# Halved deviations in the norms, forward banks used twice, 14 paired blocks and a later product copy in a two-layer metaformer kernel

## The chip, the cores and the metric

The kernel runs on one core of one Trainium2 chip. The metric is device microseconds of one execution. Before the change the median of 3 runs is 3682.4 us (3674.45 to 3685.53). One more execution was profiled: it took 3680.45 us, of which the profile's span covers 3678.4 us.

## The reference

An image batch `x` of 4 x 56 x 56 tokens of 128 channels passes two layers. Cut to what matters:

```python
x = x + _L0_conv_ref(_ln_c(x), ...)      # neighbourhood attention, 4 heads, 7x7 keys
t = _to_tokens(x)                        # 4 x 3136 x 128
t = t + _L0_ffn_ref(_ln_t(t), ...)       # spectral filters by FFT, 16 filters, gated experts
x = _from_tokens(t, x)
x = x + _L1_conv_ref(_ln_c(x), ...)      # Wself x + row sums + column sums
t = _to_tokens(x)
t = t + _L1_ffn_ref(_ln_t(t), ...)       # batch norm, then a recurrence over 3136 steps:
                                         #   y_t = sigmoid(Wx_t + y_(t-1) V^T)

def _ln_t(v, axis=-1, eps=1e-5):
    m = jnp.mean(v, axis=-1, keepdims=True)
    s = jnp.var(v, axis=-1, keepdims=True)
    return (v - m) / jnp.sqrt(s + eps)
```

`_ln_c` is the same with eps 1e-6. So there are four norms over the 128 channels, one ahead of each block.

## The kernel before, in words

Channels lie on the 128 partitions; `X` (the running sum) and `N` (the normed copy) are 128 x 12544. Each engine has its own instruction list, written out by hand in this order, and semaphores join the lists. Nothing is scheduled by a planner.

**Norm.** 28 chunks of 448 columns are taken four at a time, so a norm has 7 rounds, and there are 4 norms. A round: TensorE computes the four means by a matmul with `mean_w` (`means`, L571); VectorE subtracts them (`centre`, L1138); ScalarE squares (L916); TensorE sums the squares of the four chunks into the four 32-row quarters of bank 4, the same value in all 32 rows of a quarter (`variances`, L577); ScalarE takes the root (`deviations`, L921, 128x448); VectorE the reciprocal (`invert`, L1143, 128x448); TensorE spreads each quarter back to 128 rows with `spread_w` (`spread`, L586, three banks for four chunks, so the fourth waits for the first `scale`); VectorE multiplies (`scale`, L1149). VectorE's order is invert, centre of the next round, scale. TensorE's is variances, means of the next round, spread.

**Forward transforms.** 17 transforms (the filters as number 0, then 16 slices of tokens) go through TensorE (`turn_tokens` L724, `transform` L736), ScalarE (`keep_tokens` L990, `keep_part` L998), VectorE (`halve`, L1240 to L1244, five operations) and GpSimd (`unfold`, L459 to L465, then a store to `u_freq_d` at L473, with two buffers). The halves 0 and 1 of a transform lie in banks 0 and 1, the halves 2 and 3 in banks 2 and 3, the turned tokens in banks 4 to 7. Between the transforms VectorE prepares the expert matrices. SP's queue then moves the matrices to `m_rows` (L330) and the filters to `V_st` (25 small DMAs, L339 to L346). `M_st` is copied out of `m_rows` in 8 pieces, 6 on VectorE (`turn_matrices`, L1307, after transforms 11 to 16) and 2 on ScalarE (L1011); each piece first waits for all of `m_rows` and `V_st`.

**Frequency loop.** 49 chunks of 16 frequencies. For chunk c, TensorE forms 16 blocks of 8 output channels (`form`, from `V_c` and `M_st`) and applies them (`apply`, from `G` and `E_st`). While chunk c is applied, chunk c+1 is formed, in groups of blocks `GROUPS` (3, 3, 3, 3, 2, 2): form the group, apply the group. Blocks 0 to 11 (`HALVES = 12`) are paired: per channel one matmul of 54 rows x 64 columns on rows 0 to 53 and one on rows 64 to 117 (L758). Blocks 12 to 15 use one matmul of 118 rows x 128 columns per channel (L763). ScalarE (L1022) and VectorE (L1342) each copy a bank per block to `G`. The product of chunk c-2 is copied by ScalarE (`keep_product`, L1032) behind block 1. SP stores it (L359) and only then loads the next frequencies (`u_in` L350, `twist` L352), from which GpSimd makes `E_st` (`windows`, L488 to L502) and `V_c` (`cut_filters`, L480).

**Recurrence.** 3136 steps. Each has eight small matmuls (L868), a sigmoid of four columns on ScalarE (L1071), and, beside the sigmoid, four matmuls whose result nobody reads (L877), with `spread_w` read as 16-bit numbers for both operands (`filler`).

## Time and profile before

| | us |
|---|---|
| median of 3 runs | 3682.4 |
| lowest, highest | 3674.45, 3685.53 |
| the profiled execution | 3680.45 |
| its span | 3678.4 |
| TensorE busy | 3282.8 |
| TensorE weight loads busy | 1792.4 |
| VectorE busy | 1485.9 |
| ScalarE busy | 1570.1 |
| GpSimd busy | 579.8 |

PE is TensorE's matmul, PEld its weight load, DVE VectorE, ACT ScalarE, POOL GpSimd, SP the engine that issues most DMAs (SPq its queue). The stages follow each other in the span: loads and norm 0 to about 122 us, attention to about 735, norm 1 to 800.5, forward transforms and the first chunk to 975, the frequency loop to 1616, the inverse transforms to 1750, norm 2, the line sums and norm 3 to 1941, the batch norm to 1977, the recurrence to the end. The clock that TensorE was granted has two levels, 1.2 and 2.4 GHz; a row of a stretch shows it as a share of the higher.

### The profile page before, as it was taken

What the parts mean: (1) busy time and instruction counts of PE and PEld (TensorE: products, weight loads), DVE (VectorE), ACT (ScalarE), POOL (GpSimd) and SP (SyncE); (2) the same over time, 40 slices, a digit from 0 to 9 for tenths busy, and PEclk for the clock granted to TensorE, in tenths of its full rate; (3) what the DMA queues carried; (4) which work ended last, traced back from release to release, by engine and by line L of the source; (5) the groups of instructions that cost most, each with busy time, mean ns of one, the idle gap of its engine ahead of it and who ended that gap; (6) DMA issues with size and microseconds to landing.
All of it is one profiled execution on the core that took longest, in us unless ns stands there. A gap on an engine that the chain in (4) does not pass through costs nothing.

```text
span 3678.4 us, 165894 instructions
## 1 busy us (share of the span) xinstructions
PE 3282.8 (89%) x68861; PEld 1792.4 (49%) x68861; DVE 1485.9 (40%) x3484; ACT 1570.1 (43%) x5660; POOL 579.8 (16%) x738
## 2 busy tenths in 40 slices
PE   5999999987799999988887888888888888888888
PEld 3455555534588888878333333333333333333333
DVE  5767676685677777759782000000000000000000
ACT  3566575632466666643224333333333333333333
POOL 1011010126644444420010000000000000000000
PEclk8999999998799999989999999999999999999999
DMA  5000000035222222244000000000000000000000
GB/s 99 7 13 9 20 2 20 4 123 164 72 41 41 42 42 42 42 108 143 0 0 3 4 4 4 4 4 4 4 4 4 4 4 4 4 4 4 4 4 5
DMA packets 191634, 101.59 MB, mean 28 GB/s; under 512 B 127792, under 2 KB 179444, under 8 KB 189118
## 3 DMA queue, kind: packets, MB, share of 16 engines
q1 hardware_dynamic: 188584, 85.96, 9.9%
q0 software_dynamic: 2896, 13.64, 1.1%
q8 instruction: 89, 1.46, 0.2%
q14 instruction: 65, 0.53, 0.0%
HBM read 56.67 MB, written 42.14 MB: 27 GB/s over the span
## 4 chain that ended last, share of the span: by engine, by line
PE 48%; ACT 15%; issue 7%; DVE 4%; POOL 1%; DMA 0%; DVEq 0%; SPq 0%; ACTq 0%; POOLq 0%
PE bank L868 24%; ACT WORK L1071 14%; PE bank L780 11%; PE bank L758 4%; PE bank L763 3%; PE bank L571 1%; PE bank L813 1%; PE bank L852 1%; PE bank L860 1%; PE bank L586 1%; DVE N L1138 1%; PE bank L845 0%; PE bank L577 0%; DVE y_half L1356 0%; DVE y_half L1357 0%
## 5 line engine op out<-in xcount | busy, mean ns | idle before, releaser
L877 PE MATMUL bank<-spread_w 128*32 128x512 f16 x11656 | 1157.5, 377 | 0.0
L868 PEld LDWEIGHTS bank<-WORK,WT 128*32 128x32 f32 x25088 | 494.7, 108 | 1117.3 <-ACT WORK L1071 1116.8
L1071 ACT ACTIVATE WORK<-bank 128x4 f32<-128x4 f32 x3136 | 545.0, 174 | 1150.9 <-PE bank L868 1150.9
L868 PE MATMUL bank<-WORK,WT 128*32 128x4 f32 x25088 | 769.9, 183 | 181.3 <-ACT WORK L1071 8.3
L1447 DVE COPY WORK<-bank 112x128 f32<-112x128 f32 x112 | 32.7, 292 | 1619.4 <-PE bank L860 1619.4
L1342 DVE COPY G<-bank 128x512 f32<-128x512 f32 x784 | 496.2, 685 | 164.1 <-PE bank L758 98.8
L1022 ACT COPY G<-bank 128x512 f32<-128x512 f32 x784 | 418.7, 594 | 231.2 <-PE bank L758 148.8
L780 PE MATMUL bank<-G,E 128*32 128x128 f32 x12544 | 408.0, 277 | 4.2 <-issue 4.2
L877 PEld LDWEIGHTS bank<-spread_w 128*32 128x32 f16 x11656 | 347.6, 99 | 0.0
L780 PEld LDWEIGHTS bank<-G,E 128*32 128x32 f32 x12544 | 329.1, 110 | 25.4 <-issue 5.4
L529 POOL TENSOR_TENSOR WORK<-X,WORK 128x112 f32<-128x112 f32 x112 | 53.4, 477 | 1753.5 <-ACT WORK L1071 1753.5
L758 PE MATMUL bank<-V_c,M_st 54*128 54x64 f16 x9408 | 183.7, 192 | 15.1 <-POOL V_c L480 13.8
L758 PEld LDWEIGHTS bank<-V_c,M_st 54*128 54x128 f16 x9408 | 160.1, 95 | 55.5 <-issue 54.6
L627 PE MATMUL bank<-A 32*112 32x280 f32 x896 | 162.9, 439 | 6.7
L449 POOL TENSOR_TENSOR WORK<-A,unit 128x280 f32<-128x280 f32 x112 | 73.2, 655 | 587.6 <-PE bank L636 373.9
L1217 DVE COPY WORK<-bank 120x448 f32<-120x448 f32 x224 | 129.4, 619 | 64.6 <-PE bank L649 64.2
L916 ACT ACTIVATE SIDE<-N 128x448 f32 (+1 forms) x112 | 61.2, 577 | 188.0 <-DVE N L1138 187.8
L586 PE MATMUL bank<-SIDE,spread_w 128*128 128x448 f32 x224 | 106.9, 607 | 30.2 <-DVE SIDE L1143 28.4
L947 ACT ACTIVATE A<-A,WORK 112x280 f32<-112x280 f32 x224 | 116.5, 521 | 38.8 <-DVE WORK L1189 38.8
L947 ACT ACTIVATE WORK<-WORK 112x280 f32<-112x280 f32 x224 | 116.5, 522 | 37.7 <-DVE WORK L1189 37.7
L736 PE MATMUL bank<-table,xt 98*128 98x392 f32 x256 | 98.7, 540 | 31.7 <-DVE halves L1244 31.7
L571 PE MATMUL bank<-X,mean_w 128*128 (+1 forms) x224 | 95.3, 570 | 26.9 <-issue 12.2
(209 smaller groups left out, 3458.0 us busy)
## 6 DMA issues: line engine op xcount, KB each, us to landing
u_freq_d<-u_f POOLq DMA_DIRECT2D x16, 784.0 KB, 4.3
u_in<-u_freq_d SPq DMA_DIRECT2D x49, 256.0 KB, 3.0
y_freq_d<-y_out SPq DMA_DIRECT2D x196, 64.0 KB, 1.6
y_in<-y_freq_d SPq DMA_DIRECT2D x16, 784.0 KB
out_dram<-WORK SPq DMA_DIRECT2D x448, 14.0 KB
A<-in_x_dram SPq DMA_DIRECT2D x4, 1568.0 KB, 21.6
x_parked_d<-X SPq DMA_DIRECT2D x4, 1568.0 KB, 5.8
X<-x_parked_d SPq DMA_DIRECT2D x4, 1568.0 KB, 10.7
```

Of the source, the lines that this page charges most:

```text
L571: pe.matmul(bank[u][:, 0:CH], mean_w[:, :], X[:, ds((4 * i + u) * CH, CH)], start=True, stop=True).then_inc(ln_mean, 1)
L586: pe.matmul(bank[5 + u % 3][:, 0:CH], spread_w[:, u, :], S2[:, 1, :], start=True, stop=True).then_inc(ln_spread, 1)
L627: pe.matmul(bank[i % 3][0:TP, 0:NK], qT[p, t, :], kpad[p, r0:r0 + KR, c0:c0 + KC], start=True, stop=True).then_inc(qk_mm, 1)
L758: mm = pe.matmul(bank[3 * par + LANE[k]][:, 2 * PART * x:2 * PART * (x + 1)], M_st[rows, E_BLOCK * k + x, :], V_c[s][rows, par].rearrange( ...
L780: mm = pe.matmul(bank[6 + s][32 * j:32 * j + 32, g * C:(g + 1) * C], left.rearrange("p m b n -> p (m b n)"), G[s][:, l % 2 * 2 + l // 2, 4 ...
L868: mm = pe.matmul(bank[s][o:o + C // 4, B * t:B * t + B], WT[:, WV_R, o:o + C // 4], prev, start=False, stop=True, skip_group_check=True)
L877: pe.matmul(bank[6][o:o + C // 4, :], filler[:, o:o + C // 4], filler[:, 0:512], start=True, stop=True, skip_group_check=True)
L947: last = act.activation(logits[s][:, h, :], logits[s][:, h, :], ACT.Exp, bias=aneg[:, 4 * s + h:4 * s + h + 1], accum_out=aden[:, q % 2, t ...
L1022: act.copy(o[:, :, E_BLOCK * k:E_BLOCK * k + n], bank[LANE[k]][:, :].rearrange("p (e n) -> p n e", e=n)).then_inc(g_kept_a, 1)
L1071: act.activation(ys[:, s, B * t:B * t + B], bank[s][:, B * t:B * t + B], ACT.Sigmoid).then_inc(y_ready, 1)
L1217: dve.tensor_copy(probsT[0:120, s, c, :], bank[3 + c][0:120, 0:CH]).then_inc(p_kept_v, 1)
L1342: dve.tensor_copy(o[:, :, E_BLOCK * k + at:E_BLOCK * k + at + n], bank[3 + LANE[k]][:, :].rearrange("p (e n) -> p n e", e=n)).then_inc(g_k ...
```

## The change

Three parts of the program are written anew, all at once.

1. In the norms the sum of squares of a chunk's first 224 columns goes to the first 16 rows of its quarter of bank 4, that of the last 224 columns to the other 16 rows (`half_w`, 8 matmuls of 224 columns for 4 of 448). Root and reciprocal then have 128 x 224 elements. `spread` has 8 matmuls of 224 columns with 32 rows each, which read only the quarter that they need. `spread_w` is half as wide and is made by VectorE, by two sums over `ident`.
2. In the forward transforms the turned tokens use banks 4 and 5 alone, and the halves 0 and 1 of a transform alternate between banks 0, 1 and 6, 7. The 25 DMAs to `V_st` are issued by ScalarE after transforms 9 to 12, no longer by SP. The `M_st` copies stand at the end: on ScalarE 3, on VectorE 5, four of which come after the last `halve`. `V_c` of the first two chunks is cut ahead of the last `unfold`, whose first quarter is stored by itself; SP loads the first two chunks as soon as that quarter is stored.
3. In the loop 14 blocks are paired for 12. The waits for ScalarE's copies stand at the head of a group alone. The product is kept behind block 13.

```diff
-HALVES = 12
+HALVES = 14
+EARLY = (6, 0)
+USED_AHEAD = {0: -2, 1: -1, **{group[0]: group[0] - 1 for group in GROUPS[1:]}}
...
                 def variances(i):
-                    for u in range(4):
-                        pe.wait_ge(ln_sq, ln * NCH + 4 * i + u + 1)
-                        mm = pe.matmul(bank[4][32 * u:32 * u + 32, 0:CH], mean_w[:, 0:32], S1[:, u, :],
-                                       start=True, stop=True)
+                    for h in range(2):
+                        for u in range(4):
+                            if h == 0:
+                                pe.wait_ge(ln_sq, ln * NCH + 4 * i + u + 1)
+                            mm = pe.matmul(bank[4][32 * u:32 * u + 32, 0:HC], half_w[:, h, :], S1[:, u, h * HC:(h + 1) * HC],
+                                           start=(h == 0), stop=(h == 1), skip_group_check=True)
                     mm.then_inc(ln_var, 1)
 
                 def spread(i):
+
+                    def half(u, h):
+                        return pe.matmul(bank[5 + u % 3][:, h * HC:(h + 1) * HC], spread_w[32 * u:32 * u + 32, h, :],
+                                         S2[32 * u:32 * u + 32, 1, :], start=True, stop=True, skip_group_check=True)
+
                     pe.wait_ge(ln_rstd, ONE + ln * NCH // 4 + i + 1)
-                    for u in range(4):
-                        if u == 3:
-                            pe.wait_ge(ln_out, ONE + ln * NCH + 4 * i + 1)
-                        pe.matmul(bank[5 + u % 3][:, 0:CH], spread_w[:, u, :], S2[:, 1, :], start=True, stop=True).then_inc(ln_spread, 1)
+                    for h in range(2):
+                        for u in range(3):
+                            mm = half(u, h)
+                            if h:
+                                mm.then_inc(ln_spread, 1)
+                    pe.wait_ge(ln_out, ONE + ln * NCH + 4 * i + 1)
+                    half(3, 0)
+                    half(3, 1).then_inc(ln_spread, 1)
...
-                    act.activation(S2[:, 0, :], bank[4][:, 0:CH], ACT.Sqrt, bias=eps[:, j:j + 1]).then_inc(ln_std, 1)
+                    act.activation(S2[:, 0, :], bank[4][:, 0:HC], ACT.Sqrt, bias=eps[:, j:j + 1]).then_inc(ln_std, 1)
...
+            link(dve.tensor_reduce(picks[:, 0:8], ident[:, :].rearrange("p (g j) -> p g j", j=16), AX.X, ALU.add))
+            link(dve.tensor_reduce(picks[:, 8:10], picks[:, 0:8].rearrange("p (u h) -> p h u", u=4), AX.X, ALU.add))
+            dve.tensor_scalar(spread_w[:, :, :], picks[:, 8:10].unsqueeze(2).broadcast_to([C, 2, C]), 1.0 / 16, None,
+                              ALU.mult).then_inc(spread_set, 1)
...
             def turn_tokens(n):
 
                 for h in range(2):
-                    if n >= 2:
-                        pe.wait_ge(xt_kept, 2 * n - 3 + h)
-                    o = bank[4 + 2 * (n % 2) + h]
+                    if n >= 1:
+                        pe.wait_ge(xt_kept, 2 * n - 1 + h)
+                    o = bank[4 + h]
...
-                    if r and not h:
-                        pe.wait_ge(halved, r)
+                    if r >= 2 and not h:
+                        pe.wait_ge(halved, r - 1)
                     for p in (2 * h, 2 * h + 1):
+                        o = bank[p if h else EARLY[r % 2] + p]
...
+                if n == LPH * B - 1:
+                    pool.wait_ge(v_stacked, 16 * 25)
+                    pool.wait_ge(m_split, 1)
+                    for s in range(2):
+                        cut_filters(s, s)
+                unfold(n + 1, C, u_f[:, n % 2])
...
                 keep_part(n + 1, C)
-                if n in (12, 14):
+                if 8 <= n < 12:
+                    stack_filters(n - 8)
+                for lo in {14: (0,), 15: (16, 32)}.get(n, ()):
...
-                if n >= 10:
-                    turn_matrices(n - 10)
+                for m in {14: (0,), 15: (1, 2, 3, 4)}.get(n, ()):
+                    turn_matrices(m)
...
                 if not (isinstance(c, int) and USED_BEFORE[k] < 0):
-                    pe.wait_ge(g_kept_a, E_BLOCKS * c + USED_BEFORE[k] + 1)
+                    if k in USED_AHEAD:
+                        pe.wait_ge(g_kept_a, E_BLOCKS * c + USED_AHEAD[k] + 1)
                     pe.wait_ge(g_kept_v, E_BLOCKS * c + USED_BEFORE[k] + 1)
...
-                    if k == 1 and not (isinstance(c, int) and c < 2):
+                    if k == 13 and not (isinstance(c, int) and c < 2):
                         keep_product(c - 2, s)
```

Where instructions stand on an engine, before and now. First TensorE's last round of a norm (the four `variances` and four `spread` of chunks 24 to 27), before:

```order
L577 MATMUL bank<-SIDE,mean_w 32x448 x4
L586 MATMUL bank<-SIDE,spread_w 128x448 x4
L604 UNCONDITIONAL_BRANCH
L604 ISA
L614 ISA
L614 MATMUL bank<-N,WT 128x448 x3
```

and now:

```order
L578 MATMUL bank<-SIDE,half_w 32x224 x8
L585 MATMUL bank<-SIDE,spread_w 128x224 x8
L615 UNCONDITIONAL_BRANCH
L615 ISA
L625 ISA
L625 MATMUL bank<-N,WT 128x448 x3
```

Nothing changes its place; each matmul has become two of half the columns. Next TensorE in the loop, the last two groups of a chunk (`V_c` stands in a `form`, `G` and `E` in an `apply`), before:

```order
L752 REGISTER_ALU
L763 MATMUL bank<-V_c_87,M_st 128x128 x8
L752 REGISTER_ALU
L763 MATMUL bank<-V_c_87,M_st 128x128 x8
L780 MATMUL bank<-G_74,E_76 32x128 x16
L752 REGISTER_ALU
L763 MATMUL bank<-V_c_87,M_st 128x128 x8
L752 REGISTER_ALU
L763 MATMUL bank<-V_c_87,M_st 128x128 x8
L780 MATMUL bank<-G_74,E_76 32x128 x16
```

and now:

```order
L765 REGISTER_ALU
L766 REGISTER_ALU
L771 MATMUL bank<-V_c_87,M_st 128x64 x16
L766 REGISTER_ALU
L771 MATMUL bank<-V_c_87,M_st 128x64 x16
L793 MATMUL bank<-G_74,E_76 32x128 x16
L765 REGISTER_ALU
L766 REGISTER_ALU
L776 MATMUL bank<-V_c_87,M_st 128x128 x16
L793 MATMUL bank<-G_74,E_76 32x128 x16
```

Blocks 12 and 13 have 16 matmuls of 64 columns each for 8 of 128, and two waits stand ahead of a group. Last GpSimd at the end of the forward transforms, before:

```order
L473 DMA u_freq_d<-u_f 128x1568
L480 TENSOR_TENSOR V_c_86<-V_st,parity 118x128
L488 TENSOR_TENSOR turned_84<-u_in_78,twist_80 128x384
L491 TENSOR_TENSOR turned_85<-u_in_78,twist_80 128x384
L497 TENSOR_TENSOR E_76<-u_in_78,unit 128x16x16x2
```

and now (`halves_57` belongs to the last transform):

```order
L481 DMA u_freq_d<-u_f 128x1568
L466 TENSOR_TENSOR V_c_86<-V_st,parity 118x128
L466 TENSOR_TENSOR V_c_87<-V_st,parity 118x128
L447 TENSOR_TENSOR u_f<-halves_57 128x2x196
L451 DMA u_freq_d<-u_f 128x392
L453 TENSOR_TENSOR u_f<-halves_57 128x196
L454 TENSOR_TENSOR u_f<-halves_57 128x196
```

Both cuts of `V_c` have moved from behind the last unfold to ahead of it, and a store of a quarter stands inside it.

## Rows read from the trace of the kernel before

**Rows 1.** One chunk of the loop: its stretch, each engine's busy time, clock, DMA.

```profile
1298.27:1311.43 13.16, 13.16 (x481) 11.56 (x482) 10.12 (x16) 8.90 (x17) 6.20 (x7) 1.00 0.22 42
```

**Rows 2.** Timeline, one round of norm 0: start, us, engine, line, operation, idle before.

```profile
71.88 2.95 DVE L1143 RECIPROCAL SIDE<-SIDE 128x448 f32<-128x448 f32 x1 [0.85 <-ACT SIDE L921]
...
74.75 2.15 DVE L1138 TENSOR_TENSOR N<-X,bank 128x448 f32 x4
...
74.89 3.62 PE L586 MATMUL bank<-SIDE,spread_w 128*128 128x448 f32 x8 [0.54 <-DVE SIDE L1143]
...
76.82 1.68 DVE L1149 TENSOR_TENSOR N<-N,bank 128x448 f32 x3
...
78.44 0.96 PE L577 MATMUL bank<-SIDE,mean_w 128*32 128x448 f32 x8
78.65 0.62 DVE L1149 TENSOR_TENSOR N<-N,bank 128x448 f32 x1 [0.16 <-PE bank L586]
...
79.33 2.90 PE L571 MATMUL bank<-X,mean_w 128*128 x7
79.46 0.63 ACT L921 ACTIVATE SIDE<-bank,eps 128x448 f32<-128x448 f32 x1 [0.56 <-PE bank L577]
...
80.13 2.95 DVE L1143 RECIPROCAL SIDE<-SIDE 128x448 f32<-128x448 f32 x1 [0.85 <-ACT SIDE L921]
```

**Rows 3.** Timeline of VectorE, the last round of norm 1.

```profile
790.87 2.95 DVE L1143 RECIPROCAL SIDE<-SIDE 128x448 f32<-128x448 f32 x1 [0.91 <-ACT SIDE L921]
...
799.95 0.62 DVE L1149 TENSOR_TENSOR N<-N,bank 128x448 f32<-128x448 f32 x1 [0.56 <-PE bank L586]
```

**Rows 4.** Timeline of TensorE in attention: scores of three heads, and of one.

```profile
179.72 0.73 PE L627 MATMUL bank<-A 32*112 32x280 f32 x6
...
180.99 0.72 PE L627 MATMUL bank<-A 32*112 32x280 f32 x2
```

**Rows 5.** Timeline of TensorE in the loop, the last three groups of a chunk.

```profile
1305.12 0.91 PE L758 MATMUL bank<-V_c,M_st 54*128 54x64 f16 x48
1305.96 1.52 PE L780 MATMUL bank<-G,E 128*32 128x128 f32 x48
1307.41 1.07 PE L763 MATMUL bank<-V_c,M_st 118*128 118x128 f16 x16
1308.40 1.08 PE L780 MATMUL bank<-G,E 128*32 128x128 f32 x32
1309.42 1.07 PE L763 MATMUL bank<-V_c,M_st 118*128 118x128 f16 x16
```

**Rows 6.** Timeline of the other engines in the same chunk: product, load, first window.

```profile
1299.61 0.60 ACT L1032 COPY y_out<-bank 128x512 f32<-128x512 f32 x1
...
1302.82 0.42 SPq L350 DMA_DIRECT2D u_in<-u_freq_d  x1
...
1307.34 1.01 POOL L488 TENSOR_TENSOR turned<-u_in,twist 128x384 f32<-128x384 f32 x1 [4.68 <-DMA twist<-twist_d]
```

**Rows 7.** Timeline of GpSimd in the forward transforms and at their end.

```profile
907.53 1.00 POOL L459 TENSOR_TENSOR u_f<-halves 128x392 f32<-128x392 f32 x1 [14.44 <-DMA u_freq_d<-u_f]
...
916.42 1.00 POOL L459 TENSOR_TENSOR u_f<-halves 128x392 f32<-128x392 f32 x1 [3.67 <-DMA u_freq_d<-u_f]
...
955.14 1.02 POOL L459 TENSOR_TENSOR u_f<-halves 128x392 f32<-128x392 f32 x1
...
968.08 1.01 POOL L488 TENSOR_TENSOR turned<-u_in,twist 128x384 f32<-128x384 f32 x1 [7.29 <-DMA twist<-twist_d]
```

**Rows 8.** Timeline of VectorE there: the first copy to `M_st`.

```profile
921.57 1.88 DVE L1307 COPY M_st<-m_rows 118x2048 f16<-118x2048 f16 x1 [21.59 <-DMA V_st<-ar_v]
```

**Rows 9.** Timeline of TensorE there: the first blocks formed.

```profile
960.94 6.61 PE L758 MATMUL bank<-V_c,M_st 54*128 54x64 f16 x182 [11.06 <-POOL V_c L480]
```

**Rows 10.** The page's group of the sigmoids in the recurrence.

```profile
L1071 ACT ACTIVATE WORK<-bank 128x4 f32<-128x4 f32 x3136 | 545.0, 174 | 1150.9 <-PE bank L868 1150.9
```

**Rows 11.** Timeline of ScalarE near the end, a sigmoid with TensorE at 1.2 GHz.

```profile
3664.54 0.17 ACT L1071 ACTIVATE WORK<-bank 128x4 f32<-128x4 f32 x1 [0.41 <-PE bank L868]
```

More of the change, by code:

```diff
@@ L132, in build @@
         mean_w = sb("mean_w", [C, C])
-        spread_w = sb("spread_w", [C, 4, C])
+        spread_w = sb("spread_w", [C, 2, C])
+        half_w = sb("half_w", [C, 2, 32])
         qkvb = sb("qkvb", [C, 3])
```

97 lines of the change are left out of this document (55 added, 42 removed).

## The prediction, made before the changed kernel ran

> **What bounds the kernel now.** I read the page first (engine totals, then the 40 slices), then busy time by stretches of 50 us, which gives the stages, and then the timeline inside each stage that the change touches. No engine bounds the whole. In the frequency loop TensorE does: 13.16 of 13.16 us of a chunk at the full clock, VectorE 10.12, ScalarE 8.90, GpSimd 6.20 [rows 1]. In a norm it is a ring through four engines: a round takes 8.25 us, from reciprocal to reciprocal [rows 2]. The forward transforms alternate between VectorE and, in their last third, DMAs: VectorE waits 21.59 us for the filters' transfers to `V_st` [rows 8], and GpSimd has by then waited 14.44 us for its own store [rows 7]. Nearly half of the span is the recurrence, a chain of TensorE and ScalarE that the change doesn't order anew [rows 10].
>
> **Norms: the reciprocal and the spread.** All times in us from the reciprocal's start at 71.88 [rows 2]. Before: reciprocal to 2.95, centre to 5.0, three scales from 4.94, the last scale at 6.77 because its matmul waits for the first scale and then needs 0.75 of streaming, root at 7.58, next reciprocal at 8.25.
> Now the reciprocal has half the elements: about 1.5. The centre takes the same 2.15, so the scales start at 3.55, 2.07 behind the centre as before. Is the spread ready? The means of that round start 0.13 ahead of the root; the root is shorter by between nothing and half of 0.63, I take 0.2; so the means run from -0.6 to 2.4 (seven of their eight matmuls took 2.90 with the last one's end, so eight stream in 3.0). The spread of three chunks follows. If the three 32-row strips run beside each other it takes a quarter of 2.99, 0.75, plus some 0.2 to the semaphore: 3.35, before 3.55. Three heads' scores, on three 32-row strips, take 0.73 and one head's 0.72 [rows 4]: they do run beside each other. The last scale comes 1.83 behind the first as before, 5.38, since the fourth chunk's two halves share a strip and stream the same 0.75. From there to the next reciprocal 1.48 less 0.2: 6.66. The saving is 1.6 a round; for eight more weight loads I take 1.55. The squares and ScalarE's table load end at about 5.5, ahead of the root, and stay hidden. Six intervals of a norm give 9.3, the first root 0.2. The last round runs from 790.87 to 800.57, 9.70 [rows 3], with nothing beside it: now 1.5 for the reciprocal, 1.0 to 1.8 to the first scale (the higher or the lower clock), 1.83 to 2.6 to the last, 0.62 for it: 5.0 to 6.5. It saves 3.2 to 4.7, I take 3.9. Together 13.4 a norm, four norms 53. Ends: 40 with the strips in series (rival B), 58 with the quick tail.
> There is one more change of the array's shape per round, from the means' 128 rows to the spread's 32. In the loop, three applies take 1.45 and two 1.01 [rows 5], 0.44 each, so 0.13 are left for the change to `apply` and back. 28 times that is 3.6; it falls between 2.4 and 3.35, where 0.2 are spare, so I count nothing and keep 3.6 for the range. The Trainium skill (TensorEngine Tiling (Array Packing), Key Properties) says that changing the tiling mode drains TensorE. By that rule all 28 would be paid and the norms give 49; the row's 0.13 fits such a price but does not tell whether it is hidden.
> The preparation of `spread_w` on VectorE (three short operations) lies ahead of the token transposes, where TensorE waits for the loads of `x` anyway: nothing, at most 1.
>
> **Loop: blocks 12 and 13 paired.** Three paired blocks take 0.84 (1305.12 to 1305.96), two single ones 0.99 (1307.41 to 1308.40) [rows 5]. Two paired ones take 0.56 if all of it is proportional, 0.60 if 0.13 of it is fixed. The saving is 0.39 to 0.43, I take 0.41, times the loop's 48 chunks: 20. The copies bear it: the same number and size; ScalarE has 4.2 of 13.16 free and VectorE 3.0 [rows 1]. The nearest new wait is block 14's, for ScalarE's copy of block 13: two copies end some 1.45 after the group of two begins and it is due at 1.60. Price if it is missed: the 0.15 and what it lacks. The product no longer delays ScalarE's copy of block 2, but nothing waited for that copy before: nothing.
>
> **Loop: the product kept at block 13.** Its copy moves from 1.3 into the chunk [rows 6] to about 10.3. SP's queue stands in order: behind it the four stores of the product, then the next load, which before went out at 4.55 (1302.82) and now at 13.55, 0.8 into the next chunk of 12.75. GpSimd's first window operation starts 4.52 behind the load [rows 6], at 5.3; its work for a chunk is 6.20 [rows 1], so `E_st` and `V_c` are ready at 11.5, and TensorE asks for them at 12.75. Hidden, with 1.2 to spare. If the load took longer than 5.7, every further microsecond would cost about half of itself a chunk, since the path spans two chunks (rival C).
>
> **Forward transforms.** The early banks twice let TensorE go a transform ahead of `halve`; alone it gives 1 to 4, as VectorE then waits for the scales' DMAs instead. The larger part is the wait of rows 8 with five halvings queued behind it. When it is gone, the next late thing is GpSimd's own store, which holds it to 907.53 and again to 916.42 [rows 7]: those stores share the DMA engines with the transfers to `m_rows`, which are issued at the same time. So of the 21.59 only 14 (921.57 to 907.53) can come back there. After it GpSimd is busy without a break: an unfold with store is at most the 5.8 from 955.14 to 960.94 [rows 7, 9], 5.4 without the cut of `V_c`. The unfold of 907.53 is number 10, that of 916.42 number 11, that of 955.14 the last, number 16. I take number 11 at 915, since its store is issued some 2 sooner; five times 5.4 and 0.8 for the two cuts bring the last one to 942.8. TensorE then has two things to wait for. The first is `M_st`: the last halving needs the buffer of unfold 14, free near 937, and ends near 939.5; four copies of 1.88 [rows 8] (some slower beside GpSimd) end at 947 to 950, so the blocks begin 11 to 14 sooner than 960.94 [rows 9]. The second is the load of chunk 0: its window started 12.9 behind the start of the last unfold (968.08 against 955.14); the quarter's early store takes some 3 off: 952.7, that is 15 sooner, needed when the first 16 blocks and a group stand, some 12.5 behind the first block. I take 14. Below: 5, if the 25 small transfers, now interleaved with `m_rows` from a second queue, hold up the stores longer. Above: 30, if the stores land quickly because SP's queue is shorter.
>
> **Sum.** 53 + 20 + 14 = 87 from the profiled execution's 3680.45: 3593. Its span is 3678.4, the 2 around it stay. It lies 2 below the median of the three, within their spread of 11, so I predict 3593 for the median after.
>
> **Rivals.**
> A, the forecast: 3593, own range 3578 to 3607.
> B, the strips of the spread run one after the other or drain each time. For: the strips belong to different chunks and each carries two weight loads of 128 columns for 224 of streaming, rows 4 have 280. Then the first scale is ready at 4.1 and the last at 5.75, the round takes 7.1 and saves 1.15, a norm 10.1: 40 for 53, 3606.
> C, the product's chain binds or the pairing gains nothing. For: 1.2 spare of 12.75, and a load that waits for four stores. Against: TensorE has no idle time in rows 1, so the chain has room today. 20 less: 3613.
> D, the forward stretch gives only 5, since the stores and not `V_st` are what is late: 3602. The Trainium skill (DMA: Bandwidth & Descriptors, Issuing engines are not separate DMA queues) says that issuing from several engines only saves the time to issue. GpSimd's wait of 14.44 for its store agrees that all share the engines [rows 7].
> E, slower. The matmuls beside the sigmoids take their operands from `spread_w`, whose width is halved and whose contents are another pattern. If TensorE were granted 1.2 GHz in the recurrence, ScalarE would idle 0.41 before a sigmoid [rows 11] for 1150.9/3136 = 0.367 now [rows 10]: 0.043 times 3136 = 135, so 3728. It makes the whole slower than before from 2030 steps at the lower clock on (87/0.043). Against: count, shape and order of those matmuls stay, and 0.367 on average says that nearly all steps ran at the higher level.
>
> **Chances.** A 0.62, B 0.12, C 0.11, D 0.12, E 0.03. B, C and D can meet: all three give 3680.45 - 40 - 0 - 5 = 3635, which is rare. The range that holds 8 in 10 takes A's own range, B, D and C: 3570 to 3625, its lower end being 58 + 21 + 30 = 109, 3571. Faster by over 0.3% (11 us, about what a measurement of this kernel can tell from no change) is A to D: 0.95; within 0.3% 0.02, where several losses meet; slower 0.03.
>
> **What would show it.** Norm: reciprocals 1.5 long and 6.6 to 6.7 apart (7.1 for B), the last round 5 to 6.5. Loop: chunks of 12.75, TensorE without idle time at a chunk's head (idle on GpSimd's `V_c` or `E` for C), the load's issue right after a chunk begins. Forward: no wait of VectorE for `V_st`, GpSimd still waiting for its stores near 907, first block at 946 to 949, first apply 14 sooner. Recurrence: the same 0.54 a step. The forecast is wrong if reciprocals stand over 7.3 apart, a chunk takes over 12.9, or the first block comes after 955.

## The result, and the profile after

The changed kernel takes 3641.3 us (median of 4 runs, 3635.5 to 3645.5), the kernel before in the same session 3680.7: a ratio of 0.989, 95% interval 0.9877 to 0.9904. That is 39 us less, where 87 were forecast. The profiled execution took 3645.51 us; the sum of the prediction was made against 3680.45, so 35 of 87 came there, and 52 are to be found.

The first rows are of the changed kernel's page: the span, the busy time of the engines, the queue that fetches instructions (packets, MB, share), and the sigmoids of the recurrence [rows 10].

```profile
span 3643.3 us, 167732 instructions
...
PE 3235.3 (89%) x70093; PEld 1791.0 (49%) x70093; DVE 1447.8 (40%) x3486; ACT 1568.0 (43%) x5661; POOL 580.7 (16%) x737
...
q8 instruction: 93, 1.52, 0.2%
...
L1107 ACT ACTIVATE WORK<-bank 128x4 f32<-128x4 f32 x3136 | 545.0, 174 | 1154.2 <-PE bank L885 1154.2
```

The page tells little: VectorE has 38 us less to do, TensorE 47, and the end came only 35 sooner. I therefore cut both traces at the same instructions. In us (the two last columns are kernels of the experiments below):

| from, to | before | changed | forecast gain | gain | a_head0 | a_best |
|---|---|---|---|---|---|---|
| start, first reciprocal | 63.6 | 61.9 | 0.2 | 1.7 | 67.8 | 64.7 |
| four norms, first to last reciprocal each | 198.3 | 170.3 | 37.2 | 28.0 | 168.6 | 170.5 |
| last reciprocal of norm 0, first scores | 25.9 | 25.8 | 3.9 | 0.1 | 26.0 | 22.4 |
| first scores, means of norm 1 | 595.6 | 615.2 | 0 | -19.6 | 594.8 | 595.6 |
| means of norm 1, its first reciprocal | 6.5 | 6.3 | 0.2 | 0.2 | 6.3 | 6.3 |
| last reciprocal of norm 1, first apply | 185.4 | 178.8 | 17.9 | 6.6 | 179.7 | 174.4 |
| first apply, last apply | 652.5 | 626.9 | 20 | 25.6 | 625.9 | 624.8 |
| last apply, first reciprocal of norm 2 | 130.0 | 135.9 | 0.2 | -5.9 | 130.6 | 127.2 |
| last reciprocal of norm 2, first of norm 3 | 74.0 | 72.3 | 4.1 | 1.7 | 72.3 | 69.3 |
| last reciprocal of norm 3, first sigmoid | 46.7 | 46.4 | 3.9 | 0.3 | 46.4 | 44.1 |
| first to last sigmoid | 1694.9 | 1698.1 | 0 | -3.2 | 1698.3 | 1691.6 |
| last sigmoid, end | 5.1 | 5.5 | 0 | -0.4 | 5.5 | 5.5 |

One trace stands behind each column, and two rows vary without a change to them: the start lies between 61.9 and 68.0 in the traces of all kernels, the stretch from the last apply to norm 2 between 124.6 and 135.9.

**Attention, for which the prediction has no term, lost the most.** Here is TensorE at the return from the first image to the second, the first bursts of QKV, in the changed kernel (start, us, ..., idle before):

```profile
263.57 0.59 PE L543 MATMUL bank<-spread_w 128*128 128x512 f16 x2
266.02 2.52 PE L625 MATMUL bank<-N,WT 128*128 x6 [1.85 <-issue]
272.21 15.38 PE L625 MATMUL bank<-N,WT 128*128 x36 [3.68 <-issue]
```

and in the kernel before:

```profile
271.81 0.59 PE L544 MATMUL bank<-spread_w 128*128 128x512 f16 x2
274.69 16.05 PE L614 MATMUL bank<-N,WT 128*128 x42 [2.29 <-issue]
```

Before, one wait and then all 42 records. Now three matmuls (6 records) run, and TensorE waits again, for nothing that another engine does ("issue"). The burst behind it has a part at the lower clock: 36 records take 15.38 us, where 42 take 16.05. Counted from the first image's scores, those of the second come 5.4 us later than before, those of the third 6.8 more, of the fourth 7.0 more; 1.6 to 2.0 of each of the last two is a stretch at 1.2 GHz inside the image, and 1.9 more inside the fourth.

**A round of the norm** (norm 2 of the changed kernel), to be set beside [rows 2]:

```profile
1742.78 3.27 PE L570 MATMUL bank<-X,mean_w 128*128 x8
...
1742.91 0.45 ACT L938 ACTIVATE SIDE<-bank,eps 128x224 f32<-128x224 f32 x1 [2.12 <-PE bank L578]
...
1743.39 1.55 DVE L1185 RECIPROCAL SIDE<-SIDE 128x224 f32<-128x224 f32 x1 [0.66 <-ACT SIDE L938]
...
1744.87 2.15 DVE L1180 TENSOR_TENSOR N<-X,bank 128x448 f32 x4
...
1745.98 1.03 PE L585 MATMUL bank<-SIDE,spread_w 32*128 32x224 f32 x12
1747.15 1.68 DVE L1191 TENSOR_TENSOR N<-N,bank 128x448 f32 x3
...
1749.01 0.62 DVE L1191 TENSOR_TENSOR N<-N,bank 128x448 f32 x1 [0.17 <-PE bank L585]
...
1750.29 1.55 DVE L1185 RECIPROCAL SIDE<-SIDE 128x224 f32<-128x224 f32 x1 [0.66 <-ACT SIDE L938]
```

6.90 from reciprocal to reciprocal. Of the 24 intervals of the trace six are longer, because a stretch at 1.2 GHz falls into them. Three rounds of norm 0 by stretches (length; busy of PE, PEld, DVE, ACT, POOL; granted clock; DMA):

```profile
68.55:75.68 7.13, 6.31 (x41) 3.27 (x40) 5.92 (x9) 3.89 (x6) 0.00 (x0) 0.92 0.24 25
75.68:83.99 8.31, 7.49 (x42) 3.76 (x41) 6.35 (x9) 4.04 (x6) 0.00 (x0) 0.86 0.23 25
83.99:90.89 6.90, 6.08 (x42) 3.21 (x41) 5.92 (x10) 3.90 (x6) 0.00 (x0) 1.00 0.19 20
```

**The loop** gave more than forecast (22.9 us between b_head0 and l_head0 below, which differ in it alone). A chunk by stretch, beside [rows 1]:

```profile
1308.37:1321.04 12.67, 12.67 (x501) 11.06 (x498) 10.12 (x16) 8.89 (x17) 6.16 (x7) 1.00 0.22 43
```

TensorE's last groups in it, beside [rows 5]:

```profile
1315.13 0.87 PE L771 MATMUL bank<-V_c,M_st 54*128 54x64 f16 x48
1315.93 1.52 PE L793 MATMUL bank<-G,E 128*32 128x128 f32 x48
1317.38 0.64 PE L771 MATMUL bank<-V_c,M_st 54*128 54x64 f16 x32
1317.95 1.08 PE L793 MATMUL bank<-G,E 128*32 128x128 f32 x32
1319.03 1.06 PE L776 MATMUL bank<-V_c,M_st 118*128 118x128 f16 x16
```

The other engines around it: the product's copy, the next load, its first window and its `V_c`, beside [rows 6]:

```profile
1306.08 0.60 ACT L1068 COPY y_out<-bank 128x512 f32<-128x512 f32 x1
...
1308.97 0.42 SPq L339 DMA_DIRECT2D u_in<-u_freq_d  x1
...
1313.51 1.02 POOL L488 TENSOR_TENSOR turned<-u_in,twist 128x384 f32<-128x384 f32 x1 [6.11 <-DMA twist<-twist_d]
...
1319.35 0.40 POOL L466 TENSOR_TENSOR V_c<-V_st,parity 118x128 f16<-118x128 f32 x1
```

TensorE has no idle time; `V_c` is there at 1319.75, and the chunk that needs it starts at 1321.04.

**The forward transforms.** GpSimd's waits for its own stores, and its last full unfold; VectorE beside it; TensorE's first blocks. Beside [rows 7 to 9]:

```profile
911.95 1.00 POOL L447 TENSOR_TENSOR u_f<-halves 128x392 f32<-128x392 f32 x1 [19.70 <-DMA u_freq_d<-u_f]
...
921.21 1.01 POOL L447 TENSOR_TENSOR u_f<-halves 128x392 f32<-128x392 f32 x1 [4.05 <-DMA u_freq_d<-u_f]
...
945.62 8.95 DVE L1349 COPY M_st<-m_rows 118x2048 f16<-118x2048 f16 x4
...
946.11 2.31 POOL L455 TENSOR_TENSOR u_f<-halves 128x196 f32<-128x196 f32 x1
948.39 2.23 POOL L456 TENSOR_TENSOR u_f<-halves 128x196 f32<-128x196 f32 x1
...
956.54 1.46 PE L771 MATMUL bank<-V_c,M_st 54*128 54x64 f16 x48 [16.50 <-POOL V_c L466]
...
973.65 2.79 PE L793 MATMUL bank<-G,E 128*32 128x128 f32 x48 [2.52 <-POOL E L502]
```

VectorE no longer waits for `V_st`, but GpSimd's first wait has grown from 14.44 to 19.70, and four operations of an unfold take 2.2 to 2.3 for 0.59, one with each of VectorE's four copies. The first block comes 8.4 us sooner after norm 1's last reciprocal than before, the first apply only 6.6: it now waits 2.52 for `E`, which GpSimd makes behind its last unfold.

### The profile page after: what moved, and what is told of

The parts are those of the page before. It is cut to its first block, busy times and chain, and to the rows that moved or that the text cites. A ratio compares the mean times of both kernels' runs of the same rounds, so it can differ in the third digit from the quotient of the medians.

```text
span 3643.3 us, 167732 instructions
## 1 busy us (share of the span) xinstructions
PE 3235.3 (89%) x70093; PEld 1791.0 (49%) x70093; DVE 1447.8 (40%) x3486; ACT 1568.0 (43%) x5661; POOL 580.7 (16%) x737
## 3 DMA queue, kind: packets, MB, share of 16 engines
q8 instruction: 93, 1.52, 0.2%
## 4 chain that ended last, share of the span: by engine, by line
PE 61%; ACT 15%; issue 12%; DVE 7%; DMA 2%; POOL 2%; DVEq 0%; SPq 0%; ACTq 0%; POOLq 0%
PE bank L885 25%; ACT WORK L1107 15%; PE bank L793 11%; PE bank L771 5%; PE bank L570 3%; PE bank L660 2%; PE bank L675 2%; PE bank L625 2%; PE bank L638 2%; PE bank L585 2%; PE bank L830 2%; PE bank L776 1%; DVE WORK L1259 1%; DMA u_freq_d<-u_f 1%; PE bank L877 1%
## 5 line engine op out<-in xcount | busy, mean ns | idle before, releaser
L771 PE MATMUL bank<-V_c,M_st 54*128 54x64 f16 x10976 | 207.0, 192 | 21.0 <-POOL V_c L466 16.5
L771 PEld LDWEIGHTS bank<-V_c,M_st 54*128 54x128 f16 x10976 | 178.2, 96 | 70.4 <-issue 65.2
L830 PE MATMUL bank<-untable,y_w 98*128 98x196 f32 x512 | 101.6, 366 | 26.0 <-DVE y_w L1415 26.0
## 6 DMA issues: line engine op xcount, KB each, us to landing
A<-in_x_dram SPq DMA_DIRECT2D x4, 1568.0 KB, 17.8
```

What stands on the lines that cost most here:

```text
L771: mm = pe.matmul(bank[3 * par + LANE[k]][:, 2 * PART * x:2 * PART * (x + 1)], M_st[rows, E_BLOCK * k + x, :], V_c[s][rows, par].rearrange( ...
L830: mm = pe.matmul(bank[2 * (n % 2) + h][:, (p % 2) * QUART:(p % 2 + 1) * QUART], y_w[:, n % 2, p, r, c * C:(c + 1) * C], untable[:, c, p, r ...
```

## The experiments

Every ratio below is to the kernel before in the same session; 0.001 is 3.7 us. The kernels whose name begins with a_ are built on the changed one, those with b_ on the one before, and n_, l_ and f_ carry one part of the change alone.

### Where attention's loop lies in the code

Four kernels. In the first three one line differs:

```diff
-            with pe.Fori(0, B) as b:
+            with nc.Fori(0, B, engines=[mybir.EngineType.PE], head_slot={mybir.EngineType.PE: 0}) as b:
```

`head_slot` sets at which of the 256 places of a fetched block the loop's first instruction lies; b_head236 has 236 for 0. In a_oldfill `filler` reads a tile of its own:

```diff
+            pool.memset(fill_w[:, :, :], 0.0).then_inc(pool_set, 1)
+            for u in range(2):
+                pool.wait_ge(pool_set, 5 + u)
+                pool.memset(fill_w[32 * u:32 * u + 32, u, :], 1.0 / 32).then_inc(pool_set, 1)
...
-            filler = spread_w[:, :, :].rearrange("p u c -> p (u c)").bitcast(F16)
+            filler = fill_w[:, :, :].rearrange("p u c -> p (u c)").bitcast(F16)
```

> The changed kernel, with the first instruction of attention's image loop on TensorE placed at the start of a block of fetched instructions; nothing else differs. Theory H (position): the rewritten norm has more TensorE instructions, so the loop now starts near the end of such a block, and at each of three returns to the loop TensorE runs three matmuls of QKV and then waits 3.2 to 3.7 us for the next block, with a low-clock stretch behind it. Then the three bursts stand in one piece again, attention (first scores to the first means of norm 1) falls from 615.2 to about 600 us, and the whole is 12 to 18 us shorter than the changed kernel: about 3626. Theory F (contents of the matmuls that nobody reads): the loss in attention comes from a lower clock brought by another pattern in spread_w; then the position changes nothing: 3641.

> The kernel before, with attention's image loop on TensorE placed at the start of a block of fetched instructions. Theory H: before, the loop's place was already harmless, each return costs the one wait of 2.3 us at most, so the time stays within 4 us of 3681. It is also the ground for the runs that add one part of the change alone. Theory F: also 3681. If the place before was itself half bad, the time falls by up to 7 us.

> The kernel before, with attention's image loop placed 20 instructions short of the end of a block, about where the change has put it. Theory H: the loss of the changed kernel is made in the old kernel: the bursts of QKV are cut after a few matmuls at three returns, some 15 us more: 3696. Theory F: the pattern in spread_w is the old one, so nothing is lost: 3681.

> The changed kernel, but the matmuls that nobody reads (in attention and in the recurrence) take their operands from a tile with the old pattern (1/32 in rows 0 to 31 of the first 128 columns and rows 32 to 63 of the next). TensorE's instruction list keeps its length. Theory H: nothing changes, 3641, the cut bursts stay. Theory F: the low-clock stretches that attention gained go away, 5 to 20 us: 3621 to 3636.

| | median | ratio, 95% interval | first scores to means of norm 1 |
|---|---|---|---|
| a_head0 | 3624.2 | 0.9853 (0.9837 to 0.9868) | 594.8 |
| b_head0 | 3678.5 | 1.0000 (0.9991 to 1.0009) | 595.2 |
| b_head236 | 3689.2 | 1.0024 (1.0014 to 1.0034) | 609.0 |
| a_oldfill | 3637.7 | 0.9881 (0.9865 to 0.9896) | 615.2 |

The effect of the position shows in both directions. TensorE at the first return in a_head0, then in b_head236:

```profile
272.48 16.05 PE L625 MATMUL bank<-N,WT 128*128 x42 [2.21 <-issue]
```

```profile
272.83 3.27 PE L614 MATMUL bank<-N,WT 128*128 x8 [1.80 <-issue]
279.03 14.63 PE L614 MATMUL bank<-N,WT 128*128 x34 [2.92 <-issue]
```

Placing the head at a block's start makes the burst whole again, and attention 20.4 us shorter; placing it 20 short of a block's end in the old kernel cuts the burst and costs 13.8 (the stage), 8.8 to 10.6 (the whole). The old pattern changes nothing that can be told: a ratio of 0.9881 for 0.9890, the same stage, the same cut (in its trace 6 records, then 3.60 of waiting), the same 27.3 us at the lower clock inside attention. Theory F falls. b_head236 lost 1 less than expected in the stage and 4 to 6 less in the whole; where the rest stayed I did not follow up.

The trace also has the fetches, as queue q8 on the page: 93 transfers, 1.52 MB, so 16 KB each. Around the return in the changed kernel they start at 263.4, 269.8 and 278.8 and take about 1 us; the first three matmuls start at 266.02, some 1.7 behind the end of the first, and the rest at 272.21, 1.5 behind the end of the second. The second comes 6.4 behind the first whether it is needed or not (before: 271.6 and 278.1, 6.5 apart). From this I infer that a loop whose head has less than that left in its block waits twice; the runs forced two places only, 0 and 236. The Trainium skill (Runtime: NRT & Kernel Launch, Instruction fetch mechanics) says that instructions come in 16 KiB blocks of 256 and that a taken branch out of the window has to fetch its target first. By that rule each return costs one wait; the trace agrees, with 2.29 before. That the place in the block decides on a second wait is not in it.

### The parts alone

Each is b_head0 with the hunks of one part of the diff shown ahead: n_head0 the norm's, l_head0 the loop's, f_head0 the forward transforms'.

> The kernel before with attention's loop placed at a block's start, plus the norm's part of the change alone. Theory S (the parts add up, the norm was oversized): rounds of 6.9 us for 8.25, at the lower clock 7.1 to 8.3 in places, so 28 us over the 24 intervals, 2 to 3 at each of the norms' ends: 30 to 37 us under that kernel's 3678.5, about 3645. Rival R (the norm's gain of 53 was there and the parts disturb each other): 3626.

> The kernel before with attention's loop placed at a block's start, plus the loop's part of the change alone (14 paired blocks, waits at a group's head, product behind block 13). Theory S: chunks of 12.67 us for 13.16, 24 to 26 us less: 3653. Rival R (the loop's gain needs the new banks or the copies of M_st of the forward part): under 15 us less, over 3663.

> The kernel before with attention's loop placed at a block's start, plus the forward transforms' part alone. Theory S: the first block comes some 8 to 9 us sooner after the last reciprocal of norm 1 and the first apply some 7 (171.10 + 15.14 before), so 3672, with GpSimd's own store landing later than before and its last full unfold stretched beside VectorE's copies. Rival R (it is worth nothing or costs, and hides it in the changed kernel): 3678 or more.

| | median, lowest, highest | ratio, 95% interval | stage in its trace, b_head0 beside it |
|---|---|---|---|
| n_head0 | 3657.3, 3642.0, 3661.3 | 0.9932 (0.9917 to 0.9948) | four norms 168.6, for 198.1 |
| l_head0 | 3654.3, 3651.4, 3660.0 | 0.9931 (0.9919 to 0.9943) | first to last apply 626.8, for 649.7 |
| f_head0 | 3674.0, 3667.9, 3681.3 | 0.9983 (0.9974 to 0.9992) | last reciprocal to first apply 179.0, for 186.2 |

By the ratios 25 + 25 + 6 = 56 us, and a_head0, which has all three, is 54 below. So the parts add up, and theory S stands for the loop and the forward part. The norm's part gave less than its 30 to 37, and it is odd: 3642 in the run that was profiled, 3645 in one more, 3657 and more in four of six, a spread that the others don't have. Its profiled run also shows a wait at the recurrence's entry. The other runs have no trace.

### The strips of the spread

a_wide reads all 128 rows, 96 of them times zero:

```diff
-                        return pe.matmul(bank[5 + u % 3][:, h * HC:(h + 1) * HC], spread_w[32 * u:32 * u + 32, h, :],
-                                         S2[32 * u:32 * u + 32, 1, :], start=True, stop=True, skip_group_check=True)
+                        return pe.matmul(bank[5 + u % 3][:, h * HC:(h + 1) * HC], wide_w[:, u, h, :],
+                                         S2[:, 1, :], start=True, stop=True, skip_group_check=True)
```

> The changed kernel with attention's loop placed at a block's start (3624.2), where the eight spread matmuls of a round read all 128 rows, 96 of them times zero, for the 32 rows of their quarter. Theory P (the three strips run beside each other): the first six matmuls of a round take 2.2 us or more for 1.03, rounds 8.0 for 6.9, some 30 us in all: 3652. Theory T (they run one after the other anyway, and the 1.03 is the price of six matmuls in a row): rounds stay at 6.9, 3624. Should the low-clock stretches inside the norms come from the strips' few rows, these go away and give back some 5.

Measured: 3624.9, ratio 0.9852 (0.9837 to 0.9867), the same as a_head0. A round of it:

```profile
76.61 1.55 DVE L1190 RECIPROCAL SIDE<-SIDE 128x224 f32<-128x224 f32 x1 [0.67 <-ACT SIDE L939]
...
79.10 3.53 PE L586 MATMUL bank<-SIDE,wide_w 128*128 128x224 f32 x16
...
80.93 1.68 DVE L1196 TENSOR_TENSOR N<-N,bank 128x448 f32 x3 [0.71 <-PE bank L586]
```

Its first scale comes 4.32 behind the reciprocal for 3.76, its rounds take 7.47 for 6.90, and the four norms 179.0 for a_head0's 168.6. So theory P has the mechanism right (the strips do run beside each other) with half the price: the fourth chunk's matmuls follow without a pause here. The whole came out as theory T said, for a reason that T does not have: the 10.4 us come back elsewhere. No interval of its norms is lengthened by the clock, norm 0's end takes 24.9 for 26.0, the way from norm 2 to norm 3 69.3 for 72.3, the forward stretch 3.1 less, the inverse 2.6 less. The total of its low-clock stretches is 155 us; in a_head0, a_share, a_vsp and a_hint, all with strips, it is 206, 205, 201 and 222. The strips are faster by themselves, and TensorE is granted 1.2 GHz more often around them. (The start differs too, 61.9 for 67.8, but it varies as much without a change.)

### What TensorE does while it waits

a_idle is a_head0 with matmuls whose result nobody reads, in a norm's last round and in the inverse:

```diff
                 variances(NCH // 4 - 1)
+                for _ in range(8):
+                    pe.matmul(bank[0][:, :], filler[:, 0:C], filler[:, 0:512], start=True, stop=True, skip_group_check=True)
                 spread(NCH // 4 - 1)
...
+                if n >= 2:
+                    idle_work(2)
                 pe.wait_ge(w_made, n + 1)
```

n_idle and b_idle have the same added to n_head0 and b_head0.

> The changed kernel with attention's loop placed at a block's start, plus matmuls that nobody reads in two places where TensorE waits: eight in a norm's last round ahead of its spread, two ahead of each inverse transform from the third. Theory C (idle stretches of TensorE in a norm's last round and in the inverse transforms bring the lower clock, and it is paid in what follows): the 10.2 us stretches at the norms' ends shrink, the bursts and rounds behind them run at the full clock (1 to 3 us at each of the four), and the inverse transforms keep 12.58 us a pair for 14.05; 5 to 15 us in all, 3609 to 3619. Rival: the lower clock comes for another reason, the added matmuls only delay, 3624 to 3630.

> The kernel before with attention's loop at a block's start, the norm's part alone, and the matmuls that nobody reads in the norms' last rounds and ahead of the inverse transforms. Without them the median was 3657.3, its runs from 3642 to 3661, the profiled one at 3642. Theory C (the norm's new rounds leave TensorE more idle, the granted clock falls, and by how much differs from run to run): the median falls to 3635 to 3648 and the runs lie within 10 us. Rival (the spread has another cause, a place in the code where instructions are waited for): the median stays over 3650.

> The kernel before with attention's loop at a block's start and the same added matmuls (3678.5 without them). Theory C, where the low clock at a norm's end was there before as well: 3 to 8 us less, 3671 to 3675. If only the new norm brings it, 3678 or more. The difference of n_idle and b_idle is what the norm's part is worth where the clock doesn't fall: by theory C 33 to 40 us.

| | median, lowest, highest | ratio, 95% interval |
|---|---|---|
| a_idle | 3612.1, 3607.7, 3615.7 | 0.9824 (0.9811 to 0.9838) |
| n_idle | 3634.5, 3633.1, 3644.9 | 0.9901 (0.9885 to 0.9917) |
| b_idle | 3671.9, 3666.7, 3676.7 | 0.9995 (0.9986 to 1.0004) |

The stretch from norm 0's last reciprocal to the first scores, in the changed kernel and then in a_idle (the clock is the third number from the end):

```profile
104.74:130.50 25.76, 22.45 (x62) 11.43 (x63) 13.44 (x19) 5.77 (x8) 0.00 (x0) 0.80 0.01 2
```

```profile
105.92:128.18 22.26, 20.17 (x68) 10.02 (x67) 13.42 (x19) 5.76 (x8) 0.00 (x0) 1.00 0.03 4
```

The added work does nothing useful, and the stretch is 3.5 us shorter, 1.8 of it in the QKV burst. In the kernel before, the same stretch stands at 0.93 (113.18 to 139.09) and takes 25.9: what the new norm saved there, the lower clock took back. In the inverse, transforms that take 6.29 each at the full clock come in pairs of 14.05 where the low clock sits in every pair; the changed kernel, then a_idle:

```profile
1644.55 14.24 PE L830 MATMUL bank<-untable,y_w 98*128 98x196 f32 x64 [1.51 <-DVE y_w L1415]
1660.29 12.56 PE L830 MATMUL bank<-untable,y_w 98*128 98x196 f32 x64 [1.50 <-DVE y_w L1415]
```

```profile
1610.68 5.57 PE L834 MATMUL bank<-untable,y_w 98*128 98x196 f32 x32 [1.07 <-DVE y_w L1419]
1616.98 5.57 PE L834 MATMUL bank<-untable,y_w 98*128 98x196 f32 x32 [0.30 <-DVE y_w L1419]
```

Theory C holds. The stage from the last apply to norm 2 varies from 124.6 to 135.9 between the traces of all kernels, without a change to it, and with the added matmuls from 124.6 to 128.0; so the 5.9 lost in the first table are, as far as single traces tell, for the most part one execution's luck. For the norm: by ratio n_idle is 35 us better than b_idle, n_head0 25 better than b_head0. So about ten of the norm's gain would be a matter of the clock; the intervals of the four ratios leave this between nothing and twenty, and it is the stretches above that show it. b_idle gains nothing that the ratio can tell: eight matmuls of 1.9 us don't fill its 3.8 us wait, so it is no full counterpart.

### The forward transforms

In a_vsp the 25 transfers to `V_st` are back on SP behind those to `m_rows`:

```diff
-                if 8 <= n < 12:
-                    stack_filters(n - 8)
```

In a_share ScalarE makes six of the eight copies to `M_st`, three of them between `keep_tokens` and `keep_part`:

```diff
+                for lo in {13: (0,), 14: (16,), 15: (32,)}.get(n, ()):
+                    turn_rows(lo)
                 keep_part(n + 1, C)
...
-                for m in {14: (0,), 15: (1, 2, 3, 4)}.get(n, ()):
+                for m in {15: (0, 1)}.get(n, ()):
                     turn_matrices(m)
```

> The changed kernel with attention's loop placed at a block's start (3624.2); the 25 transfers to V_st are issued by SP again, behind those to m_rows. Theory Q (issued from ScalarE's queue they run among m_rows and make these and GpSimd's stores land later): m_rows land some 5 us sooner, GpSimd's wait of 19.7 us falls to about 14.5, V_st lands no later than before; the first block 0 to 5 us sooner, 3619 to 3624. Theory G (m_rows alone hold the store): the wait stays at 19.7, V_st lands some 8 later, 3624 to 3632.

> The changed kernel with attention's loop placed at a block's start; of the eight copies to M_st ScalarE makes six (three of them inside transforms 14 to 16), VectorE two. Theory D (beside a copy of VectorE an operation of GpSimd's unfold takes 2.3 us for 0.59, and that chain sets the first block): the unfold ahead of the cuts of V_c ends 5 us sooner, the first block and the first apply come 5 sooner, about 3619. Rival M (the copies themselves set the first block): six copies of 3.75 on ScalarE end at the same 950, the first block gains 2 or less.

a_vsp: 3621.7, ratio 0.9851 (0.9834 to 0.9869), no difference to a_head0 that can be told. GpSimd's wait is 17.8 for a_head0's 20.0, between the 14.5 of theory Q and the 19.7 of G. The last packet to `V_st` lands 42.2 us behind the first to `m_rows`, for 42.7 in a_head0, 42.1 in the changed kernel and 42.2 before; the packets to `m_rows` span 35.3 us in a_vsp and before, 37.4 in a_head0 and 37.3 in the changed kernel. So Q is right in direction, with less than half its price, and the 8 us that `V_st` was to lose by G did not come: issuing the small transfers early and from a second queue brought them nothing and cost `m_rows` 2. (f_head0, with the same move, has 38.9 and 36.0, so one trace is not every trace.) Most of what holds GpSimd's stores is `m_rows`: its next unfold starts 28.2 us behind the first packet of `m_rows` in a_vsp, 29.0 before, 30.5 in a_head0.

a_share: 3616.2, ratio 0.9832 (0.9818 to 0.9845). Its last full unfold:

```profile
932.84 0.60 POOL L454 TENSOR_TENSOR u_f<-halves 128x196 f32<-128x196 f32 x1
933.40 2.31 POOL L455 TENSOR_TENSOR u_f<-halves 128x196 f32<-128x196 f32 x1
935.68 2.25 POOL L456 TENSOR_TENSOR u_f<-halves 128x196 f32<-128x196 f32 x1
937.89 0.59 POOL L457 TENSOR_TENSOR u_f<-halves 128x196 f32<-128x196 f32 x1
```

Two copies on VectorE, two long operations. The first block comes 157.4 us behind norm 1's last reciprocal for 162.6, and the first apply as much sooner: theory D, with its 5 us (the whole is 8 less by the ratios, whose intervals overlap). The Trainium skill (SBUF — State Buffer, Who interferes with whom) says that VectorE and GpSimd share one pair of ports, which a copy can hold for a whole instruction. The rows agree: each long operation (2.31, 2.25) is about as long as a copy, and the copies are longer too, 2.28 each here for 1.88 [rows 8].

### The hint, and all together

a_hint adds `hint_back_edge=True` to a_head0's line; a_best is a_hint with the edits of a_share and a_idle.

> The changed kernel with attention's loop placed at a block's start, and a hint of the branch back at the head of each pass. Each of the three returns costs about 2.3 us of waiting for instructions now. If the hint fetches the block ahead, 3 x 2.3 = 7 us are gained: 3617. If the block fetched in between pushes it out again, 3624.

> The changed kernel with what the runs found: attention's loop at a block's start and with the hint, six copies to M_st on ScalarE, the added matmuls in norms and inverse. If the gains of the single runs add up (8 for the copies, 12 for the matmuls, 4 for the hint, from 3624.2): 3600. If the clock gives them back elsewhere, 3608 to 3612.

a_hint: 3620.6, ratio 0.9844 (0.9829 to 0.9859), not told apart from a_head0 by the intervals. In its trace each of the three returns waits 0.52 for VectorE and for no instruction, and from the last matmul of a pass to the next scores it takes 17.4 for 18.6 to 19.1, together 4 us less; attention as a whole is 597.1 for 594.8 all the same, with 20.5 us at the lower clock for 6.8:

```profile
271.72 16.05 PE L625 MATMUL bank<-N,WT 128*128 x42 [0.52 <-DVE X L1269]
```

a_best: 3598.4 (3594.1 to 3606.0), ratio 0.9801 (0.9785 to 0.9818). It beats both kernels, and the single gains over a_head0 nearly add up: 0.0052 of 0.0029 + 0.0021 + 0.0009 = 0.0059, 19 us of 22. The change that gave 39 us gives 73 with four small edits around it.

## Why the prediction was wrong, point by point

By the table above, whose forecasts add up to 87.6, the 52 are attention 19.6, the norms' rounds 9.2, their ends 10.7, the forward transforms 10.4, the inverse 6.1 and the recurrence 3.6, less 5.6 that the loop gave more and 1.5 at the start.

**The step that failed first is one that is missing.** The sum has a term for what the new norm does in its rounds, and none for the instructions that it adds ahead of attention's loop. By its sum nothing outside the named stages moves. A round has 16 matmul records more (L578 and L585, 16 each for 8 and 8) and as many weight loads, and it stands twice ahead of that loop (the rounds' loop and the last round); by the cuts and by b_head236, this shifts it to near a block's end: 19.6 us of the 52 in the profiled pair, 14 by ratio and 17 by the medians of a_head0. A smaller one of the kind stands at the entry to the recurrence's loop, where two sigmoids start 0.82 apart in the kernel before, 2.85 in the changed one and 4.24 in n_head0 (0.54 elsewhere). TensorE there in the changed kernel:

```profile
1957.16 0.24 PE L885 MATMUL bank<-WORK,WT 128*32 128x4 f32 x8 [2.37 <-issue]
```

**Norm, the round.** The strips are concurrent (rival B's premise fails by a_wide). The reciprocal has 1.55 for 1.5. The first scale comes at 3.76, forecast 3.55. The term that failed is the spread's, "3.35, before 3.55": it was mis-sized, and the centre is no longer what comes last. The spread starts at 2.59, not 2.4: the eight records of the means take 3.27, before as now (the 2.90 that the prediction reads in rows 2 is a group of seven, cut off by the window). The six halves take 1.03, not 0.75. And the change of the array's shape, counted as hidden, stands in the path with 0.09 a round: from the start of the last mean to that of the spread it is 0.47 in all 24 rounds, 0.38 in a_wide, which stays at 128 rows. Round 6.90 for 6.66; against the 6.70 that the sum leaves of 8.25, 24 times 0.20 are 4.8 of the 9.2 missing, and the clock in six intervals took the rest.

**Norm, the end.** Forecast 3.9 each, from norm 1's last round of 9.70 that was to take 5.0 to 6.5. It takes 6.69 in all four norms, just outside. Two things failed. The round of before was not 9.70 everywhere but 8.64 at norms 0 and 3, so only 1.9 were saved there. And the lower clock now covers nearly the whole round and goes on behind it. The last scale of norm 0, before, in the changed kernel and in a_idle (reciprocals at 113.18, 104.74 and 105.92):

```profile
120.44 1.37 DVE L1149 TENSOR_TENSOR N<-N,bank 128x448 f32<-128x448 f32 x2 [0.82 <-PE bank L586]
```

```profile
110.81 0.62 DVE L1191 TENSOR_TENSOR N<-N,bank 128x448 f32<-128x448 f32 x1 [0.89 <-PE bank L585]
```

```profile
108.58 2.35 DVE L1195 TENSOR_TENSOR N<-N,bank 128x448 f32<-128x448 f32 x4 [1.11 <-PE bank L585]
```

At the full clock the round takes 5.0, the fast end of the forecast. The 1.9 that the changed kernel saves there are lost again in the QKV burst: at norm 0 0.1 was left, at norm 3 0.3. n_idle's and a_idle's 22.3 for 25.9 show that 3.6 is there once TensorE keeps its clock. The prediction bounded the clock inside the last round and not behind it. About 10 us.

**Loop.** Right, and 5.6 better in the profiled pair, 3 better between b_head0 and l_head0. Two paired blocks take 0.57 (forecast 0.56 to 0.60); the pairing gave 0.36 a chunk for 0.41, since an apply behind it is 0.06 longer. The 0.13 that was left unpriced is the other three-block groups, 0.87 for 0.91 with their waits at the head. The product's chain came out by its own steps: copy at 10.4 into the chunk (10.3), load 0.6 into the next (0.8), window at 5.1 (5.3), 1.3 to spare (1.2). Rival C falls.

**Forward transforms.** Rival D's mechanism happened and more. 14 forecast, 3.6 measured beside the norm's end. Two steps failed: unfold 11 "at 915, since its store is issued some 2 sooner" came at 921.21, because `m_rows` went out 3 later (880.81 for 877.58, 1 of it because norm 1 ends 1 later in this trace; why the other 2 is open) and held the stores 1.7 longer; and "some slower beside GpSimd" was applied to VectorE's copies and not to GpSimd's own operations, which lost 1.7 to each of five copies, 8.5 us on the chain that cuts `V_c`. So the last unfold started at 956.64 for 942.8, which made `V_c` late and then `E`. The trace of before had it in view, a copy of VectorE and the first operation of an unfold beside it, 2.53 for 1.00:

```profile
925.73 1.89 DVE L1307 COPY M_st<-m_rows 118x2048 f16<-118x2048 f16 x1
...
925.97 2.53 POOL L459 TENSOR_TENSOR u_f<-halves 128x392 f32<-128x392 f32 x1 [4.34 <-DVE halves L1244]
```

**Recurrence.** Rival E falls: the same 0.54 a step, 174 ns a sigmoid, and by a_oldfill the pattern has no effect in either stage.

**Still open.** Why n_head0's runs spread over 19 us; n_idle's lie within 12, so the clock has a share, but only the fastest was traced. Also open is how much of attention's loss beyond the three cuts (some 5 us, low-clock stretches inside images) belongs to the cuts: a_hint and a_idle have such stretches too, without cuts. It is open, too, whether the hint is worth anything in the whole.

## What to carry to other kernels

An edit that changes how many instructions stand ahead of a large loop moves the loop in its fetch blocks: look for "issue" waits at each return in the trace, before and after, and fix the head's place before comparing versions. Price a faster engine's stage together with the granted clock of the stage behind it. Where two engines have been seen to stretch each other's operations, count the stretch on the one that carries the chain.

## What the runs showed of the hardware

- A return to a loop over many fetch blocks costs 1.7 to 2.2 us of waiting on TensorE with the head at a block's start (a_head0, b_head0), 5.5 in two parts in the changed kernel (1.85 and 3.68, three matmuls between), 4.6 to 4.8 with the head forced to place 236, and no wait for instructions with a hint at the head of the pass (0.52, for VectorE).
- Matmuls on three 32-row strips run beside each other (twelve records in 1.03 us), and around them TensorE is granted the higher clock less often than with the same work on 128 rows (155 us of low-clock stretches in a_wide, 201 to 222 in four kernels with strips); the medians were 3624.9 and 3624.2.
- Going from 128 rows to 32-row strips delays the next matmul by 0.09 us (0.47 for 0.38, in every round).
- The pattern of the operands of idle matmuls had no effect that can be told on the whole (0.9881 for 0.9890) or on the lower clock's share of attention (27.3 us both).
- 1.9 us of matmuls that nobody reads in a wait raised the mean granted clock of a stretch of 22 to 26 us from 0.80 to 1.00, and the stretch was 3.5 shorter (a_idle; n_idle has the same 22.3).
- An operation of GpSimd (0.59 us) beside a 16-bit copy of VectorE takes 2.2 to 2.3, about as long as the copy, which itself takes 2.2 to 2.4 for 1.88.
